# Copies of turned columns in channel order, a retimed window attention, and a patch attention that scales after the value product

**Trace summary.** How to read it: one execution, slowest core, us unless ns; L and a number is a source line. 1 busy time by engine, 2 the same in 40 slices (tenths; PEclk the granted TensorE clock), 3 DMA queues, 4 the chain that set the end, 5 groups by cost and what they waited for, 6 DMA issues and landing times. The chain is left out here.

```text
span 637.0 us, 15452 instructions; the slowest of 8 cores (632.6 to 637.0 us)
## 1 busy us (share of the span) xinstructions
PE 562.4 (88%) x5645; PEld 507.1 (80%) x5645; DVE 479.1 (75%) x662; ACT 359.1 (56%) x490; POOL 371.5 (58%) x226
## 2 busy tenths in 40 slices
PE   5758989899999999999999999978898667888776
PEld 4536989899999999999999999955786455557466
DVE  2876999998899998888888888766762676362644
ACT  4265555676676567556756765453665634353244
POOL 1219997899999999999999998210101312001220
PEclk9789999999999999999999999999999988999897
DMA  8100000000000000000000000064000000090000
GB/s 241 66 1 1 2 1 1 3 2 1 3 2 1 2 2 2 1 2 2 2 2 2 2 1 1 2 214 183 1 2 17 1 5 4 2 330 3 2 1 17
DMA packets 2521, 17.95 MB, mean 28 GB/s; under 512 B 784, under 2 KB 1168, under 8 KB 1936
## 3 DMA queue, kind: packets, MB, share of 16 engines
q1 hardware_dynamic: 2448, 16.97, 8.1%
HBM read 16.70 MB, written 0.26 MB: 27 GB/s over the span
## 5 line engine op out<-in xcount | busy, mean ns | idle before, releaser
L739 PE MATMUL l_banks<-l_vs,l_wgt_t 128*128 128x88 f32 x2304 | 345.7, 259 | 4.5 <-DVE l_picked L975 4.2
L739 PEld LDWEIGHTS l_banks<-l_vs,l_wgt_t 128*128 128x128 f32 x2304 | 343.5, 191 | 6.3 <-issue 6.2
L880 POOL TENSOR_TENSOR l_wgt<-l_hx,l_hy 128x1024 f32<-128x1024 f32 x144 | 310.1, 2172 | 21.8 <-PE l_banks L721 17.2
L721 PE MATMUL l_banks<-cst,l_wgt 128*128 128x128 f32 x1152 | 311.8, 273 | 2.6 <-POOL l_wgt L880 2.4
L820 ACT ACTIVATE l_wgt_t<-l_banks 128x1024 f32<-128x1024 f32 x144 | 147.4, 1024 | 121.9 <-PE l_banks L739 118.8
L721 PEld LDWEIGHTS l_banks<-cst,l_wgt 128*128 128x128 f32 x1152 | 202.5, 176 | 3.7 <-issue 3.7
L975 DVE TENSOR_TENSOR l_picked<-l_banks,l_pick 128x704 f32<-128x704 f32 x144 | 127.2, 883 | 33.5 <-PE l_banks L739 32.8
L981 DVE TENSOR_REDUCE l_core<-l_picked 128x8 f32<-128x792 f32 x128 | 123.4, 964 | 0.0
L947 DVE TENSOR_TENSOR l_hx<-l_om,cst 128x1152 f32<-128x1152 f32 x32 | 50.0, 1566 | 0.0
L802 ACT ACTIVATE l_hx<-l_hx 128x1152 f32<-128x1152 f32 x32 | 37.1, 1160 | 9.4 <-DVE l_hx L947 9.4
L807 ACT ACTIVATE l_hx<-l_hx 128x1152 f32<-128x1152 f32 x32 | 37.0, 1157 | 0.2
(11 more groups left out here) (400 smaller groups left out, 790.9 us busy)
## 6 DMA issues: line engine op xcount, KB each, us to landing
bands<-in_bands SPq DMA_DIRECT2D x1, 6144.0 KB, 21.8
conv<-in_conv SPq DMA_DIRECT2D x1, 4096.0 KB, 18.9
late<-in_late SPq DMA_DIRECT2D x1, 2496.0 KB, 15.1
conv<-in_conv SPq DMA_DIRECT2D x1, 1024.0 KB, 6.0
cst<-in_cst SPq DMA_DIRECT2D x1, 876.5 KB, 10.7
x<-in_x SPq DMA_DIRECT2D x2, 256.0 KB, 4.2
early<-in_early SPq DMA_DIRECT2D x1, 344.0 KB, 5.4
rows<-in_rows SPq DMA_DIRECT2D x1, 344.0 KB, 7.6
```

The costliest lines, as they stand in the source:

```text
L721: last = pe.transpose(flip[n % 2][:, p, :], wgt[:, n % 3, p].rearrange("t r x -> t (r x)"), const(cst, "ident"))
L739: last = pe.matmul(val[n % 2][:, p, 0:SC], wgt_t[:, n % 2, p, :], vs[:, g].rearrange("p c k -> p (c k)"), start=True, stop=True)
L880: pool.tensor_tensor(wgt[:, n % 3], hx[:, i % 2, u * UP:(u + 1) * UP, :].unsqueeze(2).broadcast_to([P, UP, STRIP, W]), hy[:, i % 2, u * UP ...
```

**Starting point.**

| what | us |
|---|---|
| median of 3 runs (640.16 to 640.88) | 640.56 |
| the profiled execution: its own time | 638.53 |
| the profiled execution: span in its trace, slowest core | 637.0 |
| spans of the 8 cores in the trace | 632.6 to 637.0 |
| busy in that span: PE / DVE / ACT / POOL | 562.4 / 479.1 / 359.1 / 371.5 |

**Reference program.**

```python
# L2: window attention, convolution of the values, projection, MLP
attn = softmax(einsum('whnm', q, k) + bias)
out = einsum('whnm,whmd->whnd', attn, v)
img = depthwise_conv(image_of(v), gaze_w, 9 x 9) + gaze_b
xf = shortcut + (out + windows_of(img)) @ proj_w.T + proj_b
xf = xf + gelu(_ln(xf) @ fc1_w.T + fc1_b) @ fc2_w.T + fc2_b
# L3: patches of 4 x 4 (64 keys) for heads 0..3, of 8 x 8 (16 keys) for heads 4..7
q = _ln(x) @ wq + bq
k = patches(x) @ wk + bk;  v = patches(x) @ wv + bv      # for each scale
attn = softmax(einsum('bhqd,bhkd->bhqk', qh, k) * SCALE)
o = einsum('bhqk,bhkd->bhqd', attn, v)
x = x + o @ wo + bo;  x = x + mlp(_ln(x))
```

**Change tried.** The copy to `turned` goes through the channels in its outer loop and the four columns in its inner one, so four neighbouring elements are written one after the other, and PSUM is read in steps of 128 elements. The convolution is cut into 7 pieces that begin with 5, where there were 6 that began with 8; its two copies, its turn and its projection move one unit later, and the first two projections of the attention's result move behind the last product with the values. Keys and values of the last layer are made inside the first phase, in two rounds, the 64-key scale's first; `patch_keys_values` is gone, and GpSimd's copy of the small patches with it. In the patch attention, GpSimd no longer scales the 640 probabilities of a token: TensorE turns the bare exponentials, a widened copy of the reciprocal sums (128 columns) is turned beside them, and GpSimd multiplies the 128 x 128 result of the value product by it. `keep_busy` runs are added or shortened in six places, two of them in the MLP that three layers share.

```diff
                 norm.centre(pe, 0)
                 if split is not None:
                     pe.wait_ge(*split)
-                keep_busy(pe, banks[:, 2, :], w1[0], 2)
+                keep_busy(pe, banks[:, 2, :], w1[0], 3)
                 pe.wait_ge(x_low, 1)
                 rise(0, 0)
+                keep_busy(pe, banks[:, 2, :], w1[0], 2)
                 norm.variance(pe, 0)
...
-    DONE = (0, 8, 13, 18, 23, 28, 32)
+    DONE = (0, 5, 10, 14, 19, 23, 28, 32)
...
-            return turned[:, :, b * JX:(b + 1) * JX].rearrange("p c i -> p i c"), landing[b % 4].rearrange("p (i c) -> p i c", c=C)
+            return turned[:, :, b * JX:(b + 1) * JX], landing[b % 4].rearrange("p (i c) -> p c i", c=C)
...
-                    else:
-                        project_mixed(range(0, NW // 2))
                     values(u)
+                project_mixed(range(0, NW // 2))
                 pe.wait_ge(added, NW // 2)
...
-                    if u == 1:
+                    if u == 2:
                         keep_conv(0)
...
-                patch1, patch2 = sb(embed, "l3_patch1", [P, L1N]), sb(embed, "l3_patch2", [P, L2N])
-                patches_and_queries(nc, "l3f", split.tiles[0][0], x, xs, side, side_loaded, patch1, patch2, q, w1, w2, embed_loaded, mats, vecs, cst)
-                patch_keys_values(nc, "l3kv", split.tiles[0][0], patch1, patch2, keys, values, bias_in, mats, vecs, cst)
+                patch1, patch2 = sb(embed, "l3_patch1", [P, L1N]), sb(embed, "l3_patch2", [P, NH2, L2N])
+                patches_and_queries(nc, "l3f", split.tiles[0][0], x, xs, side, side_loaded, patch1, patch2, q, w1, w2, embed_loaded, keys, values, bias_in, mats, vecs, cst)
...
+            @block.sync
+            def _(sp):
+                sp.dma_start(bias[:, :], bias_in).then_inc(bias_loaded, 16)
...
-                embed2(range(40, P2 * P2))
+                embed2(range(40, 52))
+                pe.wait_ge(biased, 1)
+                for s in range(SPLIT):
+                    pe.matmul(k1[:, s], weight(mats, "L3_wk", s * half, half), patch1[:, :], start=True, stop=True).then_inc(k_ready, 1)
+                pe.wait_ge(q_read, count)
+                for s in range(SPLIT):
+                    pe.matmul(v1[s * half:(s + 1) * half], patch1[:, :], weight(mats, "L3_wv", s * half, half), start=True, stop=True).then_inc(v_ready, 1)
+                embed2(range(52, P2 * P2))
+                keep_busy(pe, banks[:, 6, :], idle_w, 5)
...
                 pe.wait_ge(copied, 1 + groups2)
                 pe.matmul(flip2, raw2[:, :], const(cst, "sum2"), start=True, stop=True).then_inc(flipped, 1)
+                pe.wait_ge(biased, 2)
+                for s in range(SPLIT):
+                    pe.matmul(k2[:, s], weight(mats, "L3_wk", s * half, half), patch2[:, 0, :], start=True, stop=True).then_inc(k_ready, 1)
+                for s in range(SPLIT):
+                    pe.matmul(v2[s * half:(s + 1) * half], patch2[:, :, :].rearrange("c h l -> c (h l)"), weight(mats, "L3_wv", s * half, half),
+                              start=True, stop=True).then_inc(v_ready, 1)
+                keep_busy(pe, banks[:, 6, :], idle_w, 5)
 
             @block.scalar
...
+                pool.memset(keys[:, :], 0.0).then_inc(zeroed, 1)
+                pool.memset(values[:, :, :], 0.0).then_inc(zeroed, 1)
...
+                def patches(e):
+                    to, of, b = ((patch1[:, :], flip1, "L3_conv1_b"), (patch2[:, :, :], flip2.unsqueeze(1).broadcast_to([P, NH2, L2N]), "L3_conv2_b"))[e]
                     dve.wait_ge(flipped, e + 1)
-                    dve.tensor_scalar(patch[:, :], flip, column(vecs, b), None, ALU.add).then_inc(biased, 1)
+                    dve.tensor_scalar(to, of, column(vecs, b), None, ALU.add).then_inc(biased, 1)
+
+                def spread_keys(e):
+
+                    part, of, size = ((slice(0, half), k1, L1N), (slice(half, P), k2, L2N))[e]
+                    raw = raw_k[part, :, 0:size]
+                    dve.wait_ge(k_ready, SPLIT * (e + 1))
+                    for s in range(SPLIT):
+                        dve.tensor_scalar(raw[:, s], of[:, s], column(vecs, "L3_bk", s)[part], None, ALU.add).then_inc(k_biased, 1)
+                    dve.wait_ge(k_biased, SPLIT * (e + 1))
+                    shape = [half, NH2, size]
+                    mask = const(cst, ("half1", "half2")[e])[part].unsqueeze(2).broadcast_to(shape)
+                    for s in range(SPLIT):
+                        to = (keys[part, 0:NH2 * KEYS1].rearrange("p (h s l) -> p h s l", h=NH2, s=SPLIT)[:, :, s] if e == 0
+                              else keys[part, NH2 * KEYS1:SCORES].rearrange("p (s h l) -> p s h l", h=NH2, s=SPLIT)[:, s])
+                        dve.tensor_tensor(to, raw[:, s].unsqueeze(1).broadcast_to(shape), mask, ALU.mult).then_inc(k_spread, 1)
+
+                def bias_values(e):
+                    dve.wait_ge(v_ready, SPLIT * (e + 1))
+                    dve.tensor_tensor(raw_v[:, e], (v1, v2)[e], bias[:, :], ALU.add).then_inc(v_biased, 1)
+
+                patches(0)
+                dve.wait_ge(zeroed, 2)
+                spread_keys(0)
+                dve.wait_ge(bias_loaded, 16)
+                bias_values(0)
                 dve.wait_ge(v_biased, 1)
                 dve.tensor_tensor(values[:, 0:NH2, 0:half], raw_v[:, 0].unsqueeze(1).broadcast_to([P, NH2, half]),
                                   const(cst, "vhead1").rearrange("p (h c) -> p h c", h=NH2), ALU.mult).then_inc(v_spread, 1)
+                patches(1)
+                spread_keys(1)
+                bias_values(1)
...
-def patch_keys_values(nc, tag, idle_w, patch1, patch2, keys, values, bias_in, mats, vecs, cst):
...
-        prob, prob_t = ph.sb("prob", [P, 2, SCORES]), ph.sb("prob_t", [P, 2, SCORES])
-        mixed = ph.sb("mixed", [P, 2, TILE])
+        prob, prob_t = ph.sb("prob", [P, 2, SCORES]), ph.sb("prob_t", [P, 2, SCORES + TILE])
+        raw, mixed = ph.sb("raw", [P, 2, TILE]), ph.sb("mixed", [P, 2, TILE])
+        wide = ph.sb("wide", [P, 2, 2 * NH2, HD])
...
+                def widen(n):
+
+                    pool.wait_ge(rsum_ready, n + 1)
+                    if n >= 2:
+                        pool.wait_ge(flipped, n - 1)
+                    pool.tensor_copy(wide[:, n % 2], stat[:, n % 2, 2].rearrange("p b h -> p (b h)").unsqueeze(2).broadcast_to([P, 2 * NH2, HD])).then_inc(widened, 1)
+
+                widen(0)
                 for n, j in pairs(HNT):
-                    pool.wait_ge(rsum_ready, n + 1)
-                    for br, p in enumerate(branches(prob[:, j])):
-                        pool.tensor_tensor(p, p, spread(stat[:, j, 2], br), ALU.mult).then_inc(prob_ready, 1)
+                    if n + 1 < HNT:
+                        widen(n + 1)
+                    pool.wait_ge(out_read, n + 1)
+                    if n >= 2:
+                        pool.wait_ge(proj_ready, n - 1)
+                    pool.tensor_tensor(mixed[:, j, :], raw[:, j, :], prob_t[:, j, SCORES:SCORES + TILE], ALU.mult).then_inc(shared, 1)
 
             @block.tensor
...
                 def flips(n):
-                    pe.wait_ge(prob_ready, 2 * (n + 1))
+
+                    pe.wait_ge(exp_ready, n + 1)
                     if n:
                         pe.wait_ge(evacuated, n)
                     for m in range(NV):
-                        last = pe.transpose(flip[:, m * P:(m + 1) * P], prob[:, n % 2, m * P:(m + 1) * P], const(cst, "ident"))
+                        pe.transpose(flip[:, m * P:(m + 1) * P], prob[:, n % 2, m * P:(m + 1) * P], const(cst, "ident"))
+                    pe.wait_ge(widened, n + 1)
+                    last = pe.matmul(flip[:, SCORES:SCORES + TILE], wide[:, n % 2].rearrange("p h d -> p (h d)"), const(cst, "ident"),
+                                     start=True, stop=True)
                     last.then_inc(flipped, 1)
...
                 def projection(n):
-                    pe.wait_ge(out_read, n + 1)
+                    pe.wait_ge(shared, n + 1)
                     pe.matmul(proj[n % 2], weight(mats, "L3_wo"), mixed[:, n % 2, :], start=True, stop=True).then_inc(proj_ready, 1)
 
                 scores(0)
                 scores(1)
-                keep_busy(pe, banks[:, 1, :], idle_w, 7)
+                keep_busy(pe, banks[:, 1, :], idle_w, 3)
                 for n in range(HNT):
                     if n + 2 < HNT:
                         scores(n + 2)
-                    if n == 1:
-                        keep_busy(pe, banks[:, 1, :], idle_w, 4)
                     flips(n)
                     if n >= 2:
                         projection(n - 2)
...
                 projection(HNT - 2)
                 attend(HNT - 1)
                 nextnorm.variance(pe, 0)
+                keep_busy(pe, flip[:, 0:CH], idle_w, 2)
                 projection(HNT - 1)
+                keep_busy(pe, flip[:, 0:CH], idle_w, 2)
                 nextnorm.spreads(pe, 0)
```

(32 more changed lines are left out.)

**Estimate beforehand.** The prediction took chains through VectorE, no single engine, to bound the changed stretch. Its terms, 1.4 + 1 + 2 + 1 + 0.5, sum to 5.9 us, from 640.56 to 634.7 us, range 631.5 to 638 us.

**Effect.** The edit hardly moved the run time (-0.41%).

The kernel after takes 637.11 us (median of 5 runs, 635.51 to 638.72) where the kernel before takes 640.16 us (638.85 to 640.88); the ratio is 0.9959 with a 95% interval of 0.9941 to 0.9978. That is 1.4 to 3.8 us less, where 5.9 us were forecast. In the traces the stretches up to the window attention vary by some 2 us from core to core and execution to execution (its first turn starts at 495.4 to 499.4 us on the cores of before, 498.3 to 501.2 us on those of after). Behind it three stretches vary too: from the convolution to the MLP by 0.8 us over the cores of before and 3.0 us over those of after, the last MLP from 12.9 to 15.3 us before and 13.1 to 14.3 us after, and the patch attention, which takes 24.3 us on three cores of before and 23.1 to 23.3 us on all others.

A forecast was written before the change was run, and what follows sets the result against it.

The forecast's parts named there:

- cutting the convolution into seven pieces that begin with 5: Window layer: first unit begins after 120 matmuls, not 192; one unit less behind the convolution; net gain about 1 us.
- The copies: Window layer, before the convolution: copies written in runs of four take 0.7 to 0.9 us, about 1.4 us off VectorE's chain.
- Keys and values: Last layer: the large scale's half fits into VectorE's 2.76 us idle time and one phase boundary goes; 2 us gained.
- The patch attention: Last layer: GpSimd's 1.40 us per tile counts once, at the end; about 1 us gained after the longer hand-over.
- The last MLP: 256-column matmuls take 398 ns, partly at the lower clock; added matmuls keeping TensorE busy may shorten this; 0.5 us counted.
- The shared MLP: MLP code shared by three layers: the new runs of idle matmuls fall into waits, nothing gained or lost.

**Why the prediction was wrong.**

The direction was right and the size was not: the time fell by 2.6 us by the ratio of 0.9959 (1.4 to 3.8 us), where 5.9 us were forecast. Point by point:

**The main cause: cutting the convolution into seven pieces that begin with 5, where there were six that begin with 8, was taken for a gain of 1 us, and it costs time.** The step that failed said that the first attention unit begins earlier, that "one unit less" stays behind the convolution, and that the two projections of the attention's result, which come later, cost less than that. Seven pieces in eight units do leave one unit less behind the convolution, but its projection, which was done ahead of the last turn of probabilities, now falls behind it, and the projection of the attention's result has to wait for it. On the slowest cores the latter begins 3.71 us after the last turn where it began 0.49 us after it: 0.92 us of the difference is a longer wait (for ScalarE's copy of the turned convolution), 1.94 us the convolution's projection and 0.36 us the value product. The last turn comes 2.0 us earlier, counted from the convolution's start (29.6 us where it was 31.6, medians over the cores), and the next norm 6.4 us behind it where it was 3.1, so some 1.3 us are lost. With this cut alone in the kernel before, the stretch from the convolution's start to the MLP took 42.38 us where it was 41.33, and the kernel 641.4 us against 640.1, ratio 1.0016 (1.0000 to 1.0032). With everything but this cut the ratio was 0.9915 (0.9893 to 0.9936), 5.4 us less than before; with six pieces that begin with 5, and the projections in their old places, it was 0.9920 (0.9894 to 0.9945), 5.1 us less. Those two come near what was forecast of the whole (4.9 us without the term of this cut). In their one traced execution the stretches from the window layer's first turn on give less, 4.0 and 4.9 us, so the closeness is in part luck.

**The copies** in channel order were put at 1.4 us, with 0.7 to 0.9 us for each. They took 0.68 us on VectorE and 0.59 on ScalarE, the turning fell from 14.86 to 13.64 us, and alone in the kernel before they kept all of it: 13.21 us of turning, the convolution's stretch unchanged at 41.33 us, ratio 0.9977. This step held. The Trainium skill, page "SBUF — State Buffer", section "Door 1: The DMA port swizzle", says that SBUF works in 16-byte lines and that an access which crosses to a new line pays. The trace agrees as far as it goes: runs of four 4-byte elements took 589 ns where single ones took 1185. No run here had runs of two or of eight.

**Keys and values** inside the last layer's first phase were put at 2 us; from the large patches' bias to the first scores 6.37 us pass where it was 8.20, and alone in the kernel before the merge gave the same 6.37 us and a ratio of 0.9964. This step held. The bias of the small patches came 3.68 us after that of the large ones where it was 3.04, as TensorE does the large scale's products in between; that is contained in the 6.37.

**The patch attention** was put at 1 us, because GpSimd's 1.40 us on the last tile go. They do go from the way to the last turn, and the norm's reciprocal comes 20.4 us after the first scores where it was 21.3. But first scores to MLP took 23.25 us where it was 23.14, and with the old patch attention put back whole in the kernel after 23.13 us. The term was 1 us and measured nothing. Two things stand in the way in TensorE's order. One is the hand-over, which the forecast had too small: from ScalarE's last copy to the projection 0.80 us pass where it was 0.14, as GpSimd's multiplication (0.46 us) and two hand-overs stand between them, and the spreading of the norm's factors comes behind that projection. The other is the pair of idle matmuls added between the projection and the spreading: they take 0.54 us there, when the reciprocal has been ready since 0.33 us before the projection began. An estimate from these rows is that about 0.5 us of the lost gain is theirs; no run left them out alone.

**The last MLP** was put at 0.5 us for TensorE's clock. The stretch fell from 13.65 to 13.06 us, and its granted clock was 1.00 (2.4 GHz) on six cores and 0.88 on two, where it had been 0.65 to 0.87 on all eight. On the slowest core of before it was 0.53 (mostly 1.2 GHz) over 10.6 us, after a stretch at 1.00 in which TensorE had been busy 5.77 of 7.40 us; on that of after it stayed at 1.00 behind 6.10 of 7.50 us. That the medians of two executions show the forecast's size is in part luck: with the old patch attention and its old idle matmuls, but the new ones of the MLP, the stretch was 13.07 us, and with everything but the new cut of the convolution 14.26 us. Over four kernels of each kind, 32 cores each, it averages 14.1 us with the MLP's old idle matmuls and 13.5 us with the new ones, and it was over 14.5 us on 15 cores with the old ones and on none with the new. So the new ones probably cut off the long cases; they were not tried by themselves.

**The shared MLP** was put at nothing gained or lost, because its new idle matmuls fall into waits. In the first layer they don't: one new pair takes 0.46 us in TensorE's order right ahead of the matmuls for the variance, which would not have had to wait. From the norm's first matmul to those 4.40 to 4.43 us pass on all 32 cores of the four kernels that have the new runs, and 3.94 to 3.96 us on all 32 of the four that have the old. In the window layer's MLP the same stretch is 3.21 us with both: there TensorE waited 0.8 us for ScalarE's squares before, and 0.3 us after. This step failed for one layer of three and takes back most of what the last MLP gained.

The sum of the terms as measured: 1.2 + 1.8 + 0.6 + 0.1 (the shorter stretch before the patches) less 1.5 (the cut of the convolution inside the full change), 0.1 and 0.5 (the first layer's MLP), about 1.6 us. From the window layer's first turn to the last matmuls 131.52 us pass where it was 134.47, 2.95 us less (medians of parts do not add up to the median of the whole); with the first layer's 0.46 us off, 2.5 us are left, and the timed runs gave 2.6.

**What to carry to other kernels.**

Follow each piece of work that a retiming moves to what then stands beside it: here the block of 2 us that went behind the last turn let that turn come 2.0 us earlier, and made what follows it 3.3 us longer, as a wait for another engine came with it. Cutting finer and moving later are two changes; here the shorter first piece gained nothing clear of the spread, and the seventh piece cost some 2 us. Work that is moved from a long stream to a small last step saves nothing where the small step adds hand-overs of its own to the chain that ends the stage. Idle matmuls that keep TensorE busy are free only where TensorE would wait anyway: check, for each place that shares the code, that a wait at least as long as they are stands right behind them.

**What the runs showed of the hardware.**

Reading PSUM in steps of 128 elements cost the copies nothing that shows: 589 ns for 512 elements on ScalarE, where its contiguous copies out of PSUM of the same size (`l2a_prob_t`) take about 600; the new copies are as fast as contiguous ones, so writing to SBUF in single elements 160 bytes apart was the whole of the extra 0.6 us.

TensorE waits in the convolution for nothing that the profile can name ("issue"), some 6 to 8 us in all in each kernel (median over the cores). Waits of TensorE from 505 to 545 us, line and total, times, longest, before:

```profile
PE l2a_work L1536 <- issue: 4.8, 3, 2.1
...
PE l2a_out L1556 <- issue: 2.1, 1, 2.1
```

and after:

```profile
PE l2a_work L1537 <- issue: 3.3, 3, 1.3
...
PE l2a_out L1557 <- issue: 2.2, 2, 1.9
...
PE l2a_banks L1516 <- issue: 1.4, 1, 1.4
```

From 505 to 545 us of the kernel before the instruction queue (q8) moved 9 packets and 0.15 MB. The Trainium skill, page "Runtime: NRT & Kernel Launch", section "Instruction fetch mechanics", says that instructions are fetched in blocks of 16 KiB and that crossing into a new block is mostly hidden. The packets have that size here, 0.15 MB over 9, and the waits, up to 2.1 us each, could be such crossings where they are not hidden; no run changed the number of the convolution's matmuls, so the tie is argued and not shown. The cut moved these waits (one of them now stands in a score product, 1.4 us) and did not shorten them.
